# A three-layer cross-attention kernel on one core: fc2, its norm, the transposes of the normalised rows and layer 2's projections one step later in the slot

## The chip, the core and the metric

The kernel runs on one core of a Trainium2 chip. The metric is the device time of one execution in microseconds (us), the median of several runs.

## What is computed

Sixteen sequences of 256 rows and 256 features, 16 heads of 16 features. Cut to what matters here:

```python
x = cross_attention_block(x, ctx)          # "layer 0" and "layer 1" of the kernel, and the two-layer MLP
    mask0 = 1 - all(x == 0, axis=2)
    x1 = layernorm(x + mha(x, x, Wq1, Wk1, Wv1, mask0, causal=True))
    x2 = layernorm(x1 + mha(x1, ctx, Wq2, Wk2, Wv2, mask1, causal=False))
    z  = relu(x2 @ fc1_w.T + fc1_b) * mask0
    z  = (z @ fc2_w.T + fc2_b) * mask0
    x3 = layernorm(x2 + z)
out = cross_attention(x3, ctx, key_mask)   # "layer 2": its keys come from ctx, its queries from x3
    attn = softmax(where(key_mask, q @ k.T / 4, -inf))
    out  = layernorm(x3 + (attn @ v) @ Wo.T + bo)
```

Layer 2 multiplies its queries with keys of the context, so its keys and values do not wait for anything in the slot, while its queries wait for x3, the rows after the MLP and its norm.

## The kernel before the change

**Units and slots.** A unit `u` is one sequence in one layer. Units go in the order: four sequences through layer 0, the same four through layer 1, the same four through layer 2, and then the next group of four; 48 units in all. Time is cut into slots of 16 steps. In slot `s` unit `s` is projected (queries, keys, values), unit `s-1` has its row maxima taken (one head a step), unit `s-2` has its scores exponentiated from step 4 on (unit `s-3` in steps 0 to 3), unit `s-3` has its attention output transposed, divided, added to the residual and normalised, and unit `s-4`, if it is of layer 1, goes through fc2 and the norm behind it. So fc2 and layer 2's projections stand in the slots `s` whose own unit is of layer 2: four slots of every twelve, sixteen in all. In the first three of a group of four, unit `s-3` is of layer 1 (residual, norm, `x_T`, fc1); in the fourth it is of layer 2 (`z_T`, the output projection `wo`, residual, norm).

**The order.** It is written out by hand in `TASKS` (L75): for each step a list of tasks, each with the unit it works on (`since`, counted back from the slot) and the layers for which it is done. `slot_tasks` (L131) puts the step's maxima, scores and values products ahead of that list. Every engine walks the same sequence and runs its part of each task, so within one engine nothing overtakes, and a task that waits holds up what stands behind it on that engine.

**What a task is.** On TensorE: `maxima` writes bank `mb` (L649; two banks, so it waits until VectorE has reduced the head two steps back), `scores` writes `eb` (L681; waits for the exponentials of two heads back), `values` (V below, L697) runs at steps 1, 5, 9 and 13, `max_T` (L661) at step 0 turns the row maxima of the last unit and needs all sixteen reductions. The projections come in halves, `_a` and `_b`, of four fp32 or six fp16 matmuls each (L540, L548). `ffn_T` and `x_T` (L575) transpose the normalised rows `xn`; `o_T` (L707) transposes the attention output `oT`. They share three banks `pj` in rotation: a job waits until the job three places ahead of it has been taken out of its bank. In the fourth slot of a group that makes `wo` wait for the taking of the queries, and the next `max_T` for that of `z_T`.

On ScalarE: the exponentials (L812), `take_o1` copies `po` to `oT` (L817), the `_b` of a projection takes keys or queries out of the bank twice, as fp32 and as an fp16 high part (L793), `x_T` and `ffn_T` are taken with gain and bias (L823), fc1 with a ReLU (L842). On VectorE: one reduction per step (L949), the residuals (L977, L1002), the norm's statistics (L985 to L990), `scaled` writes `xn` (L1015), `divide` (L964, L967), `take_v` (L935), and `key_on` (L925, L927), which makes layer 2's column of ones for the softmax sum out of the key mask. On GpSimd: the inverse root (L463), the low fp16 part of queries and keys (L445), and gain and bias of the norms (L475 to L485). SyncE moves the high and low parts into the unit's `stack` (L365) and, last, for layer 2, the mask row (L373); the maxima of the next slot wait for all nine transfers.

Of the kernel before, what the change touches and what calls it, by code (L numbers as in the profile page):

```python
# [72 lines left out]
ANY = (0, 1, 2)  # L73

TASKS = {  # L75
    0: [("max_T", 2, ANY), ("keep_T", 1, (1,)), ("fc2_a", 4, (1,)), ("q_a", 0, (0,)), ("row_mask", 4, (0,))],
    1: [("take_v", 1, (0,)), ("fc2_b", 4, (1,)), ("mask0", 1, (0,)), ("ffn_residual", 4, (1,))],
    2: [("k_a", 0, (2,)), ("mask_row", 4, (0,)), ("q_a", 0, (1,))],
    3: [("ffn_norm", 4, (1,)), ("k_b", 0, (2,)), ("q_b", 0, (0,))],
    4: [("q_b", 0, (1,)), ("q0", 0, (1,)), ("ffn_scaled", 4, (1,))],  # L80
    5: [("last_values", 3, ANY), ("key_on", 0, (2,)), ("q0", 0, (0,)), ("take_o1", 3, ANY), ("k_a", 0, (1,))],
    6: [("ffn_T", 4, (1,)), ("o_T", 3, ANY), ("divide", 3, ANY), ("split_x", -1, (0,)), ("k_a", 0, (0,))],
    7: [("residual", 3, (1,)), ("k_b", 0, (1,)), ("q_a", 0, (2,)), ("q_b", 0, (2,)), ("k_b", 0, (0,)),
        ("residual", 3, (0,))],
    8: [("z_T", 3, (2,)), ("norm", 3, (0, 1))],
    9: [("v_a", 0, (2,)), ("e0", 0, (1,))],
    10: [("v_b", 0, (2,)), ("wo_a", 3, (2,)), ("take_v", 0, (2,)), ("scaled", 3, (1,)), ("wo_b", 3, (2,)),
        ("v_a", 0, (1,)), ("scaled", 3, (0,)), ("v_b", 0, (1,)), ("residual", 3, (2,))],
    11: [("take_v", 0, (1,)), ("e0", 0, (0,)), ("count", 0, (0, 1))],
    12: [("x_T", 3, (1,))],  # L90
    13: [("norm", 3, (2,)), ("keep_T", 0, (0,)), ("take_o0", 2, ANY), ("split_context", 2, (0,)),
        ("x_T", 3, (0,))],
    14: [("v_a", 0, (0,)), ("fc1_a", 3, (1,)), ("fc1_b", 3, (1,))],
    15: [("v_b", 0, (0,)), ("scaled", 3, (2,))],
}

JOBS_OF = {
# [1013 lines left out]
```

## Time and profile before

| | us |
|---|---|
| median of 3 runs | 1177.16 (1175.89 to 1180.21) |
| the profiled execution | 1177.39 |
| its span in the profile | 1175.0 |
| TensorE busy | 1059.5 (90%) |
| VectorE busy | 860.9 (73%) |
| ScalarE busy | 700.2 (60%) |
| GpSimd busy | 433.7 (37%) |

A busy TensorE is not TensorE at its peak: matmuls overlap and their ends are modelled, so what counts below is the time from one matmul's start to the next one's. In the timeline a row is a run of equal instructions; "x2" are two of them, the time is the run's, and a bracket at its end gives the idle time of the engine before it and what ended that. PEclk is the clock granted to TensorE, as a share of 2.4 GHz. A stretch of a slot is counted here from one `max_T` to the next.

### The profile page before, as it was taken

The page shows a single profiled execution, that of the slowest core. Times are in us where ns is not written, and L with a number is a line of the kernel's source. Part 1 is how long each engine was busy: PE and PEld are TensorE (multiplying, and loading weights), DVE is VectorE, ACT ScalarE, POOL GpSimd, SP SyncE. Part 2 cuts the span into 40 slices and gives each one's busy share as a digit, 9 for nine tenths or more (in the row PEclk, how much of TensorE's full clock was granted, in tenths as well). Part 3 has the DMA queues.
Part 4 walks back from the last instruction along what each step waited for, and adds up shares of the span by engine and source line. Part 5 has one row for each costly group of instructions (what it writes and reads, how often), then busy time and mean ns, then how long its engine had stood idle before and what let it go on. Part 6 is the DMA issues. An engine that isn't in the chain of part 4 may idle for free.

```text
span 1175.0 us, 26240 instructions
## 1 busy us (share of the span) xinstructions
PE 1059.5 (90%) x10112; PEld 752.0 (64%) x10112; DVE 860.9 (73%) x1948; ACT 700.2 (60%) x1400; POOL 433.7 (37%) x377
## 2 busy tenths in 40 slices
PE   3889999999999999999999999998999999998985
PEld 2567756666677766666677766665667775665642
DVE  2767886777777877776878778777777787777652
ACT  2346665666656666666665656656666565665553
POOL 3124444334233434443333434334323343444322
PEclk7799999999999999999999989999999998999998
DMA  7753332224434323233445333223444432323200
GB/s 151 160 87 52 62 58 38 38 46 82 84 81 86 63 38 56 37 52 59 83 86 88 57 60 51 38 37 55 86 79 92 78 53 38 55 42 51 38 20 18
DMA packets 82370, 74.50 MB, mean 63 GB/s; under 512 B 11668, under 2 KB 82116, under 8 KB 82116
## 3 DMA queue, kind: packets, MB, share of 16 engines
q1 hardware_dynamic: 82248, 72.83, 34.6%
q8 instruction: 81, 1.33, 0.6%
q14 instruction: 41, 0.34, 0.1%
HBM read 17.54 MB, written 4.20 MB: 19 GB/s over the span
## 4 chain that ended last, share of the span: by engine, by line
PE 50%; DVE 29%; DVEq 8%; issue 4%; DMA 4%; ACT 3%; SPq 1%; POOL 1%; ACTq 1%; POOLq 0%
PE pj L540 12%; DVE rowmax L949 11%; PE po L697 8%; DVEq L879 6%; PE pj L548 6%; PE mb L649 5%; PE eb L681 4%; PE pj L707 4%; DVE xn L1015 3%; DMA stack<-len_bias 3%; DVE y L977 2%; DVE keep L912 2%; DVE stats L985 2%; DVE blockmax L946 2%; ACT probs L812 1%
## 5 line engine op out<-in xcount | busy, mean ns | idle before, releaser
L812 ACT ACTIVATE probs<-eb 128x512 f32<-128x512 f32 (+1 forms) x768 | 418.7, 563 | 328.8 <-PE eb L681 185.6
L949 DVE TENSOR_REDUCE rowmax<-mb 128x2 f16<-128x512 f32 x512 | 338.7, 691 | 104.6 <-PE mb L649 94.5
L649 PE MATMUL mb<-stack 65*128 65x256 f16 x1024 | 200.8, 278 | 30.1 <-DVE rowmax L949 27.1
L681 PE MATMUL eb<-stack 66*128 66x256 f16 x1024 | 197.8, 275 | 5.4 <-DMA stack<-negmax 2.0
L445 POOL TENSOR_TENSOR hl<-qk,hl 128x512 f16<-128x512 f32 x96 | 113.7, 1184 | 237.1 <-ACTq L796 236.9
L697 PE MATMUL po<-probs,vt 128*32 128x256 f32 x3072 | 197.5, 376 | 1.0 <-ACT probs L812 1.0
L946 DVE TENSOR_REDUCE blockmax<-mb 128x3 f16<-128x384 f32 x256 | 138.0, 554 | 56.1 <-PE mb L646 51.5
L463 POOL TENSOR_TENSOR rstd<-var_eps,minus_half 128x2 f32<-128x2 f32 x64 | 44.9, 702 | 301.4 <-DVE var_eps L990 301.4
L649 PEld LDWEIGHTS mb<-stack 65*128 65x128 f16 x1024 | 84.0, 98 | 107.0 <-DVE rowmax L949 68.7
L697 PEld LDWEIGHTS po<-probs,vt 128*32 128x32 f32 x3072 | 81.4, 111 | 70.4 <-issue 29.9
L681 PEld LDWEIGHTS eb<-stack 66*128 66x128 f16 x1024 | 96.1, 99 | 27.3 <-ACT probs L812 10.7
L540 PE MATMUL pj<-xT,w_sb 128*128 128x256 f32 x384 | 99.1, 395 | 0.0
L475 POOL TENSOR_TENSOR x<-xn,rows_sb 128x512 f32<-128x512 f32 x48 | 61.1, 1272 | 51.6 <-DVEq L1019 51.6
L643 PE MATMUL mb<-stack 65*128 65x128 f16 x256 | 58.2, 227 | 22.7 <-DMA stack<-len_bias 15.1
L540 PEld LDWEIGHTS pj<-xT,w_sb 128*128 128x128 f32 x384 | 70.8, 198 | 9.7
L645 PE MATMUL mb<-stack 65*128 65x256 f16 x256 | 71.7, 280 | 0.0
L675 PE MATMUL eb<-stack 66*128 66x256 f16 x256 | 70.6, 276 | 0.4 <-ACT probs L812 0.4
L817 ACT COPY oT<-po 128x512 f32<-128x512 f32 x96 | 56.5, 588 | 19.4 <-PE po L697 19.4
L492 POOL TENSOR_TENSOR ctxm<-ctx_hl,mrow 128x1024 f16<-128x1024 f16 x16 | 34.2, 2138 | 85.9 <-ACTq L830 85.9
L1015 DVE TENSOR_SCALAR xn<-y,meanvar,rstd 128x256 f32<-128x256 f32 x128 | 59.9, 509 | 5.8 <-POOL rstd L463 5.8
L548 PE MATMUL pj<-x_hl,w_hl 128*128 128x256 f16 x384 | 56.9, 290 | 8.0 <-DVE w_hl L1042 8.0
L482 POOL TENSOR_TENSOR x<-x,rows_sb 128x512 f32<-128x512 f32 x48 | 61.5, 1282 | 6.9
(105 smaller groups left out, 1872.2 us busy)
## 6 DMA issues: line engine op xcount, KB each, us to landing
stack<-hl SPq DMA_DIRECT2D x384, 128.0 KB, 4.2
stage<-in_xT SPq DMA_DIRECT2D x16, 256.0 KB, 3.4
x<-in_x SPq DMA_DIRECT2D x16, 256.0 KB, 2.9
stage<-in_ctxT SPq DMA_DIRECT2D x16, 256.0 KB, 3.4
out_y<-xn SPq DMA_DIRECT2D x16, 256.0 KB, 2.2
rows_sb<-in_rows SPq DMA_DIRECT2D x1, 1408.0 KB, 8.2
w_sb<-in_weights SPq DMA_DIRECT2D x1, 1280.0 KB, 11.5
stack<-negmax SPq DMA_DIRECT2D x48, 8.0 KB, 1.8
```

What stands on the lines that cost most here:

```text
L445: pool.tensor_tensor(hl[u % 2][:, side, 1], qk[u % 2][:, side], hl[u % 2][:, side, 0], ALU.subtract).then_inc(lo_ready, 1)
L540: mm = pe.matmul(dst, lhs(k), rhs(k), start=(k == 0), stop=(k == KT - 1))
L548: mm = pe.matmul(dst, lhs(a, k), rhs(b, k), start=(n == 0), stop=(n == len(order_of_parts) - 1))
L645: pe.matmul(dst[:, P:3 * P], st[rws, 0, h, P:SEQ], st[rws, 1, h, :], start=True, stop=False)
L649: mm = pe.matmul(dst[:, t * SEQ:(t + 1) * SEQ], st[rws, 0, h, t * P:(t + 1) * P], st[rws, 1, h, :], start=True, stop=True)
L675: pe.matmul(dst[:, 0:SEQ], st[:, 1, h, 0:P], st[:, 0, h, :], start=True, stop=False)
L681: mm = pe.matmul(dst[:, t * SEQ:(t + 1) * SEQ], st[:, 1, h, t * P:(t + 1) * P], st[:, 0, h, :], start=True, stop=True)
L697: mm = pe.matmul(po[VW * j:VW * (j + 1), g % 2, lo:SEQ], vt[u % VTILES][:, t, HG * g + j, :], pr[:, j, t * SEQ:t * SEQ + SEQ - lo], start= ...
L812: act.activation(probs[g % 2][:, h % HG, 0:cols_used], eb[n % 2][:, 0:cols_used], ACT.Exp, scale=SCALE).then_inc(probs_ready, 1)
L946: dve.tensor_reduce(blocks[:, h, :], src[:, 0:3 * P].rearrange("p (b t) -> p b t", b=3), AX_X, ALU.max).then_inc(mb_free, 1)
L949: dve.tensor_reduce(most[:, :, h], src[:].rearrange("p (t k) -> p t k", t=ST), AX_X, ALU.max).then_inc(mb_free, 1)
L1015: a = dve.tensor_scalar(xn[:, t, :], y[:, t, :], meanvar[:, t, 0:1], rstd[:, t:t + 1], ALU.subtract, ALU.mult)
```

## The change

Only the table `TASKS` changes; no instruction is added or removed. `fc2_a`, `fc2_b`, its residual, `ffn_scaled` and `ffn_T` each go to the next step, and layer 2's keys and `x_T` of layer 1 too; the two halves of layer 2's queries go from step 7 to steps 8 and 9, its values from 9 and 10 to 10 and 11, `fc1_b` from 14 to 15, and `key_on` from 5 to 14. `ffn_norm` stays in step 3, behind the first half of the keys.

```diff
--- before.py
+++ after.py
@@ -73,25 +73,24 @@
 ANY = (0, 1, 2)
 
 TASKS = {
-    0: [("max_T", 2, ANY), ("keep_T", 1, (1,)), ("fc2_a", 4, (1,)), ("q_a", 0, (0,)), ("row_mask", 4, (0,))],
-    1: [("take_v", 1, (0,)), ("fc2_b", 4, (1,)), ("mask0", 1, (0,)), ("ffn_residual", 4, (1,))],
-    2: [("k_a", 0, (2,)), ("mask_row", 4, (0,)), ("q_a", 0, (1,))],
-    3: [("ffn_norm", 4, (1,)), ("k_b", 0, (2,)), ("q_b", 0, (0,))],
-    4: [("q_b", 0, (1,)), ("q0", 0, (1,)), ("ffn_scaled", 4, (1,))],
-    5: [("last_values", 3, ANY), ("key_on", 0, (2,)), ("q0", 0, (0,)), ("take_o1", 3, ANY), ("k_a", 0, (1,))],
-    6: [("ffn_T", 4, (1,)), ("o_T", 3, ANY), ("divide", 3, ANY), ("split_x", -1, (0,)), ("k_a", 0, (0,))],
-    7: [("residual", 3, (1,)), ("k_b", 0, (1,)), ("q_a", 0, (2,)), ("q_b", 0, (2,)), ("k_b", 0, (0,)),
-        ("residual", 3, (0,))],
-    8: [("z_T", 3, (2,)), ("norm", 3, (0, 1))],
-    9: [("v_a", 0, (2,)), ("e0", 0, (1,))],
-    10: [("v_b", 0, (2,)), ("wo_a", 3, (2,)), ("take_v", 0, (2,)), ("scaled", 3, (1,)), ("wo_b", 3, (2,)),
+    0: [("max_T", 2, ANY), ("keep_T", 1, (1,)), ("q_a", 0, (0,)), ("row_mask", 4, (0,))],
+    1: [("take_v", 1, (0,)), ("fc2_a", 4, (1,)), ("mask0", 1, (0,))],
+    2: [("fc2_b", 4, (1,)), ("mask_row", 4, (0,)), ("q_a", 0, (1,)), ("ffn_residual", 4, (1,))],
+    3: [("k_a", 0, (2,)), ("ffn_norm", 4, (1,)), ("q_b", 0, (0,))],
+    4: [("k_b", 0, (2,)), ("q_b", 0, (1,)), ("q0", 0, (1,))],
+    5: [("last_values", 3, ANY), ("ffn_scaled", 4, (1,)), ("q0", 0, (0,)), ("take_o1", 3, ANY), ("k_a", 0, (1,))],
+    6: [("o_T", 3, ANY), ("divide", 3, ANY), ("split_x", -1, (0,)), ("k_a", 0, (0,))],
+    7: [("ffn_T", 4, (1,)), ("residual", 3, (1,)), ("k_b", 0, (1,)), ("k_b", 0, (0,)), ("residual", 3, (0,))],
+    8: [("q_a", 0, (2,)), ("z_T", 3, (2,)), ("norm", 3, (0, 1))],
+    9: [("q_b", 0, (2,)), ("e0", 0, (1,))],
+    10: [("v_a", 0, (2,)), ("wo_a", 3, (2,)), ("scaled", 3, (1,)), ("wo_b", 3, (2,)),
         ("v_a", 0, (1,)), ("scaled", 3, (0,)), ("v_b", 0, (1,)), ("residual", 3, (2,))],
-    11: [("take_v", 0, (1,)), ("e0", 0, (0,)), ("count", 0, (0, 1))],
-    12: [("x_T", 3, (1,))],
-    13: [("norm", 3, (2,)), ("keep_T", 0, (0,)), ("take_o0", 2, ANY), ("split_context", 2, (0,)),
+    11: [("v_b", 0, (2,)), ("take_v", 0, (1, 2)), ("e0", 0, (0,)), ("count", 0, (0, 1))],
+    12: [],
+    13: [("x_T", 3, (1,)), ("norm", 3, (2,)), ("keep_T", 0, (0,)), ("take_o0", 2, ANY), ("split_context", 2, (0,)),
         ("x_T", 3, (0,))],
-    14: [("v_a", 0, (0,)), ("fc1_a", 3, (1,)), ("fc1_b", 3, (1,))],
-    15: [("v_b", 0, (0,)), ("scaled", 3, (2,))],
+    14: [("key_on", 0, (2,)), ("v_a", 0, (0,)), ("fc1_a", 3, (1,))],
+    15: [("fc1_b", 3, (1,)), ("v_b", 0, (0,)), ("scaled", 3, (2,))],
 }
 
 JOBS_OF = {
```

The line numbers of the changed file are smaller by one. Three places, in the instruction order of an engine:

ScalarE, a slot of layer 2, from the exponentials of steps 1 and following to the taking of `ffn_T`; `qk` and `hl` are the keys, `xT` is `ffn_T`. Before:

```order
L812 ACTIVATE probs<-eb 128x512 x3
L793 ACTIVATE qk<-pj,cols_sb 128x256 x2
L793 ACTIVATE hl<-pj,cols_sb 128x256 x2
L812 ACTIVATE probs<-eb 128x512 x2
L817 COPY oT<-po 128x512
L812 ACTIVATE probs<-eb 128x512
L823 ACTIVATE xT<-pj,cols_sb 128x256 x2
```

and after the change:

```order
L811 ACTIVATE probs<-eb 128x512 x4
L792 ACTIVATE qk<-pj,cols_sb 128x256 x2
L792 ACTIVATE hl<-pj,cols_sb 128x256 x2
L811 ACTIVATE probs<-eb 128x512
L816 COPY oT<-po 128x512
L811 ACTIVATE probs<-eb 128x512 x2
L822 ACTIVATE xT<-pj,cols_sb 128x256 x2
```

One exponential that stood between the keys and the copy to `oT` now stands ahead of the keys, and one more stands between `oT` and `xT`.

TensorE, the same slot, from `mb` and `eb` of step 6 to the queries (`pj<-xT,w_sb`). Before:

```order
L697 MATMUL po<-probs,vt 32x256 x8
L649 MATMUL mb<-stack 128x256 x2
L681 MATMUL eb<-stack 128x256 x2
L575 MATMUL pj<-ident,xn 128x128 x4
L707 MATMUL pj<-ident,oT 128x128 x8
L649 MATMUL mb<-stack 128x256 x2
L681 MATMUL eb<-stack 128x256 x2
L540 MATMUL pj<-xT,w_sb 128x256 x4
```

and after the change:

```order
L680 MATMUL eb<-stack 128x256 x2
L706 MATMUL pj<-ident,oT 128x128 x8
L648 MATMUL mb<-stack 128x256 x2
L680 MATMUL eb<-stack 128x256 x2
L574 MATMUL pj<-ident,xn 128x128 x4
L648 MATMUL mb<-stack 128x256 x2
L680 MATMUL eb<-stack 128x256 x2
L539 MATMUL pj<-xT,w_sb 128x256 x2
```

The transposes of `oT` stand ahead of those of `xn`, and between the latter and the queries there is only one pair of `mb` and `eb`.

VectorE, the last slot of a group of four, from the residual of layer 2 (before the change: from the reductions behind `divide`) to the scaling of the next rows (`y<-pj,x` is that residual, `vt<-pj,rows_sb` is `take_v`). Before:

```order
L949 TENSOR_REDUCE rowmax<-mb 128x2 x4
L935 SCALAR_TENSOR_TENSOR vt<-pj,rows_sb 128x16x16 x2
L1002 TENSOR_TENSOR y<-pj,x 128x512
L949 TENSOR_REDUCE rowmax<-mb 128x2 x3
L985 BN_STATS stats<-y 128x6 x2
L988 BN_AGGR meanvar<-stats 128x2 x2
L990 TENSOR_SCALAR var_eps<-meanvar 128x2
L949 TENSOR_REDUCE rowmax<-mb 128x2 x2
L1015 TENSOR_SCALAR xn<-y,meanvar,rstd 128x256 x2
```

and after the change:

```order
L1001 TENSOR_TENSOR y<-pj,x 128x512
L948 TENSOR_REDUCE rowmax<-mb 128x2
L934 SCALAR_TENSOR_TENSOR vt<-pj,rows_sb 128x16x16 x2
L948 TENSOR_REDUCE rowmax<-mb 128x2 x2
L984 BN_STATS stats<-y 128x6 x2
L987 BN_AGGR meanvar<-stats 128x2 x2
L989 TENSOR_SCALAR var_eps<-meanvar 128x2
L948 TENSOR_REDUCE rowmax<-mb 128x2
L924 TENSOR_SCALAR key_on<-key_i 128x2
L926 COPY vt<-key_on 128x32
L948 TENSOR_REDUCE rowmax<-mb 128x2
L1014 TENSOR_SCALAR xn<-y,meanvar,rstd 128x256 x2
```

`take_v` comes from ahead of the residual to behind the first reduction after it, and `key_on` with its copy comes in ahead of the slot's last reduction.

## Rows read from the trace of the kernel before

**Rows 1.** The page, part 4: the chain that ended last, by engine
```profile
PE 50%; DVE 29%; DVEq 8%; issue 4%; DMA 4%; ACT 3%; SPq 1%; POOL 1%; ACTq 1%; POOLq 0%
```

**Rows 2.** Stretches: us, busy of PE, PEld, DVE, ACT, POOL; PEclk, DMA share, GB/s
```profile
179.70:206.52 26.82, 24.72 (x197) 16.48 (x197) 19.06 (x44) 16.23 (x34) 11.03 (x10) 0.94 0.27 41
...
786.91:811.99 25.08, 22.92 (x195) 15.60 (x195) 18.86 (x43) 16.16 (x34) 11.05 (x10) 1.00 0.34 54
811.99:836.86 24.87, 22.44 (x194) 15.78 (x194) 18.14 (x40) 15.54 (x32) 7.36 (x7) 1.00 0.30 55
...
1091.75:1118.16 26.41, 23.80 (x194) 17.26 (x194) 18.44 (x40) 15.14 (x31) 6.23 (x6) 0.94 0.27 41
```

**Rows 3.** Timeline of TensorE, stretch 786.91 to 811.99: start, us, line, tiles
```profile
788.09 0.38 PE L649 MATMUL mb<-stack 65*128 65x256 f16 x2
...
789.62 1.13 PE L540 MATMUL pj<-w_sb,hT 128*128 128x256 f32 x4
790.59 0.39 PE L649 MATMUL mb<-stack 65*128 65x256 f16 x2
...
791.03 0.82 PE L548 MATMUL pj<-ctx_hl,w_hl 128*128 128x256 f16 x6
...
792.78 0.38 PE L649 MATMUL mb<-stack 65*128 65x256 f16 x2
...
796.78 0.66 PE L575 MATMUL pj<-ident,xn 128*128 128x128 f32 x4 [0.93 <-DVE xn L1015]
797.27 1.04 PE L707 MATMUL pj<-ident,oT 128*128 128x128 f32 x8
798.14 0.38 PE L649 MATMUL mb<-stack 65*128 65x256 f16 x2
...
800.44 0.38 PE L649 MATMUL mb<-stack 65*128 65x256 f16 x2
...
806.25 0.66 PE L575 MATMUL pj<-ident,xn 128*128 128x128 f32 x4 [0.69 <-DVE xn L1015]
807.09 0.39 PE L649 MATMUL mb<-stack 65*128 65x256 f16 x2 [0.18 <-DVE rowmax L949]
...
809.09 1.89 PE L540 MATMUL pj<-xT,w_sb 128*128 128x256 f32 x8
...
811.25 0.38 PE L649 MATMUL mb<-stack 65*128 65x256 f16 x2
```

**Rows 4.** Timeline of ScalarE, the same stretch
```profile
792.98 0.84 ACT L793 ACTIVATE qk<-pj,cols_sb 128x256 f32<-128x256 f32 x2
793.71 0.84 ACT L793 ACTIVATE hl<-pj,cols_sb 128x256 f16<-128x256 f32 x2
794.80 1.09 ACT L812 ACTIVATE probs<-eb 128x512 f32<-128x512 f32 x2 [0.24 <-issue]
795.77 0.59 ACT L817 COPY oT<-po 128x512 f32<-128x512 f32 x1
...
797.47 1.02 ACT L823 ACTIVATE xT<-pj,cols_sb 128x256 f32<-128x256 f32 x2 [0.61 <-PE pj L575]
```

**Rows 5.** Timeline of the SyncE queue, the same stretch
```profile
804.87 0.60 SPq L373 DMA_DIRECT2D stack<-key_bias  x1
```

**Rows 6.** Source line L373, the mask row into the stack: issue to landing
```profile
DMA to landing us min/median/max: 3.5/3.9/5.1
```

**Rows 7.** Timeline of VectorE, the same stretch
```profile
797.47 0.69 DVE L925 TENSOR_SCALAR key_on<-key_i 128x2 f32<-128x2 int32 x1
...
798.33 0.69 DVE L949 TENSOR_REDUCE rowmax<-mb 128x2 f16<-128x512 f32 x1
...
804.81 0.75 DVE L935 SCALAR_TENSOR_TENSOR vt<-pj,rows_sb 128x256 f32<-128x256 f32 x2
```

**Rows 8.** Timeline of GpSimd, the same stretch
```profile
796.85 1.29 POOL L475 TENSOR_TENSOR x<-xn,rows_sb 128x512 f32<-128x512 f32 x1 [0.60 <-DVEq L1019]
```

**Rows 9.** Timeline of VectorE, stretch 811.99 to 836.86
```profile
831.69 0.69 DVE L1002 TENSOR_TENSOR y<-pj,x 128x512 f32<-128x512 f32 x1 [1.04 <-PE pj L540]
```

## The prediction

> **What bounds the kernel now.** The page first: half of the chain of waits that ended last lies on TensorE, another 29% on VectorE [rows 1]. So time is lost where TensorE, which works strictly in order, stands still for another engine. The change touches only the sixteen slots of layer 2, so the view of stretches comes next: a stretch, from one `max_T` to the next, takes 25.08 us in the third slot of a group and 24.87 in the fourth, at full clock. Six of the sixteen show a granted clock of 0.94, which is a short piece at 1.2 instead of 2.4 GHz; the first and the last of these six stand in the rows. In the last one that costs 26.41 − 24.87 = 1.5 us [rows 2].
>
> Then the timeline of TensorE in one undisturbed stretch [rows 3]. From start to start, a pair of `mb` and `eb` takes 0.44 (790.59 to 791.03), a pair with V 1.53 (788.09 to 789.62), half of fc2 0.97, half of the keys 0.66 (two halves and one pair from 791.03 to 792.78), the transposes of `xn` 0.49, those of `oT` 0.87, half of fc1 or of the queries 0.86 (809.09 to 811.25 is two halves and a pair). Twelve pairs, four pairs with V, two halves of fc2, four of keys and values, two transposes of `xn`, one of `oT` and four halves of queries and fc1 make 5.28 + 6.12 + 1.94 + 2.64 + 0.98 + 0.87 + 3.44 = 21.3. The other 25.08 − 21.3 = 3.8 us are `max_T` itself (0.2) and waits. The two large waits carry their releaser: `ffn_T` at 796.78 and `x_T` at 806.25 wait for `xn` from VectorE, 0.93 and 0.69 us of idle time, and `mb` at 807.09 comes 0.35 after `x_T` could have let it go. These are what a later step for the transposes can remove.
>
> **The change, part by part.** I follow a stretch in the new order, counted from the end of the second half of the keys, called E.
>
> *First three slots, removed.* `ffn_T` now follows two steps after `ffn_scaled`, `x_T` three after `scaled`. Both `xn` are then done over 1 us before TensorE gets there, so both waits and their followers go.
>
> *First three slots, added at `o_T`.* ScalarE begins to take the keys 0.20 after their last matmul (792.78 to 792.98 [rows 3, 4]) and is free 1.82 later (794.80), an exponential takes 0.49 (two from 794.80 to 795.77), the copy to `oT` 0.59 [rows 4]. In the old order two steps stand between the keys and `o_T`, and `ffn_T` besides. Now `oT` is done at E + 0.20 + 1.82 + 0.49 + 0.59 = E + 3.10. TensorE has a pair with V and a pair to do, 1.53 + 0.44 = 1.97. `o_T` waits for 1.1 us, for ScalarE in place of VectorE.
>
> *Added at the queries.* `o_T` used to lie between `ffn_T` and its use; now only one pair does. The taking starts 0.20 after `ffn_T` and lasts 1.02 (797.47 [rows 4]), against 0.44 of cover: 0.06 for the signal added, 0.84 us. *At fc1* the same: `x_T` in step 13, fc1 in step 14, one pair of cover, 0.84 us. *At step 12*, 0.3: the exponential that `eb` needs stands behind the taking of the queries (0.20 + 1.82 + 0.60 + 0.06 = 2.7 against 2.4 of TensorE's work).
>
> So the waits become 1.1 + 0.84 + 0.84 + 0.3, with `max_T`'s 0.2 3.3 in place of 3.8. `max_T` itself comes without delay, since fc1's second half now covers the last reduction. I take 0.45 us per stretch, since some hundredths of delay go with every hand-over, twelve times: **−5.4**. In the slot ahead of a group, where only `x_T` and fc1 move, a wait for a reduction behind `x_T`'s old place stays, and I count nothing there.
>
> *The stack's DMAs.* The queries' two halves go by a step and two steps, and eight transfers and a mask row follow them on SyncE's queue. The old order had the queries done at 800.44 and the mask row issued at 804.87, 4.43 later [rows 3, 5]; it lands 3.9 after that in the median, 3.5 to 5.1 [rows 6]. That was 808.8, and the next slot's maxima start at 811.25: 2.5 us to spare. In the new order the queries end at E + 9.4 (`o_T` at 3.10, then 0.87, a pair 0.44, `ffn_T` 0.49, a pair and the wait 1.28, 0.86, a pair with V 1.53, 0.86), the row lands at E + 17.8 (17.4 to 19.0), and the next maxima can start at E + 17.8 (from the queries' end two pairs with values 2.2, a pair and its wait 0.74, a pair with V 1.53, `x_T` 0.49, then 1.28 until fc1 can start, and 2.16 for fc1 with a pair). The reserve is gone; I take 0.2 us per stretch (bounds 0 and 1.1): **+2.4**.
>
> *Fourth slot of a group.* It has no residual, `x_T` or fc1 for layer 1. It gets the same waits at `o_T` and at the queries, and two more. `wo` uses the bank in which the queries lie; the queries end only 1.10 ahead of it now, and their taking needs 0.20 + 1.57 + 0.06 (1.57 from 792.98 to the end of `hl`, 794.55 [rows 4]), so `wo` waits for 0.7. E is 6.3 after `max_T` (0.2 for itself, three pairs 1.32, one with V 1.53, fc2 1.94, keys 1.32), the queries end 9.4 + 0.49 later (`z_T` is between), and `wo` 1.83 + 1.73 behind that: 19.8 after `max_T`. In the old order it ended about 0.2 ahead of `y`, which starts at 831.69 [rows 9], so 19.5 after `max_T`. From there to the next `max_T`, 5.4 us, VectorE was the bound without a gap: residual, three reductions, statistics, two reductions. Into this chain the change puts `take_v`, about 0.7 (0.75 busy at 804.81), and `key_on` with its copy, 0.86 from 797.47 to 798.33 [rows 7]. The next `max_T` comes at 19.8 + 5.4 + 0.7 + 0.86 = 26.8 in place of 24.87: 1.9 us, four times, **+7.6**. The bounds are 0.3 (both inserts are absorbed) and 2.1 us.
>
> How long `key_on` takes is open. Two elements per partition took 0.69 us, and it ended at 798.16 while GpSimd's product ran from 796.85 to 798.14 [rows 7, 8]: it looks held up by that. The Trainium skill (GPSIMD Engine Reference, 1. Specifications) says that GpSimd and VectorE share their SBUF interfaces, with contention for some of VectorE's modes; the trace agrees. By that rule `key_on` would take about 0.3 with its copy in the fourth slot, where GpSimd has no product at that time, and the sum would be 4 × 0.55 = 2.2 lower, an estimate. In the other three slots it comes under GpSimd's four products and would be longer, in front of a reduction that is not due for another microsecond. I stay with the row.
>
> *The clock.* The falls come where TensorE has stood still for `ffn_T` or `x_T`, and cost some 1.5 each [rows 2]. The new waits are single and shorter, but the fourth slot's end gets a long one. I take five falls in place of six: **−1.5**.
>
> **Sum:** −5.4 + 2.4 + 7.6 − 1.5 = +3.1 on 1177.39, the profiled execution, which lies 0.2 above the median: **1180.5 us**. About 0.5%, 5.9 us, is what a measurement of this kernel can tell from no change.
>
> **Rivals.**
> 1. *Slower: the mask row lands late.* At the late bound of [rows 6] it lands at E + 19.0, and the next maxima wait 1.1 us in twelve stretches: 13.2 in place of 2.4, **1191**. It decides from a landing time of 4.0 us on; each 0.1 beyond costs 1.2. For it: no reserve is left. Against it: the median is below that.
> 2. *Faster: the clock holds.* Without its longest waits TensorE keeps 2.4 GHz in all sixteen: −9.0 in place of −1.5. With no wait for the mask row the sum is −5.4 + 7.6 − 9.0 = −6.8, **1171**; with the lower bound of the fourth slots, 1.2 in place of 7.6, it is −13.2, 1164. For it: the waits that preceded falls are gone. Against it: what comes in place is hardly shorter in sum.
> 3. *The loss of the fourth slot is absorbed* by the slot behind it, which has waits of its own: 3.1 − 7.6 = −4.5, **1173**. Against it: those waits follow from TensorE's and VectorE's own order and move along.
>
> **Chances.** Forecast 0.50, with a range of its own of 1174 to 1186; rival 1 0.22, rival 2 0.16, rival 3 0.12. Faster by over 0.5% (below 1171) are two thirds of rival 2 and a third of rival 3, with a tail of the forecast 0.16; slower by over 0.5% (above 1183) is most of rival 1 and a quarter of the forecast, 0.32; the rest, 0.52, lies within 0.5%. Eight in ten lie between 1168 and 1191, which leaves out the far half of rival 2 and what of rival 1 goes beyond its price.
>
> **What would show it.** In the profile after: `ffn_T` and `x_T` wait no longer for `xn`; `o_T` waits about 1.1 for `oT`, the queries and fc1 about 0.8 each for `xT`; the first three stretches of a group take 24.5 to 25.0; the fourth takes 26 to 27, with `take_v` and `key_on` in VectorE's chain ahead of `max_T`; the mask row lands within 0.3 of the next maxima. The prediction is wrong if `o_T` starts without waiting, if the fourth stretch stays at 25, or if the mask row comes 1 us late.

## The result and the profile after

The changed kernel takes **1183.7 us** (median of 20 runs, 1175.4 to 1194.6), the kernel before 1175.1 (20 runs beside them): a ratio of 1.0076, 95% interval 1.0047 to 1.0105. The prediction was 1180.5, 1168 to 1191. As a change that is +8.6 us, where the forecast had +3.1: it had started from 1177.39, 2.3 us above the median of these 20 runs. The profiled execution took 1184.76 with a span of 1182.5. Ratios, here and below, leave out the few runs that are over 1.5% above the fastest of their kernel, among them the 1194.6 here and two of the six runs of experiment 2.

The chain that ended last, in the page of after, against [rows 1]:

```profile
PE 60%; DVE 16%; ACT 10%; DMA 5%; DVEq 4%; issue 3%; SPq 2%; ACTq 1%; POOL 0%; POOLq 0%
```

VectorE has lost 13 points, ScalarE has won 7. The stretches of after (us, busy PE, PEld, DVE, ACT, POOL, then PEclk): the third slot of a group, the fourth, and the slot behind it:

```profile
788.21:813.22 25.01, 22.67 (x195) 15.68 (x194) 19.09 (x43) 16.11 (x35) 11.02 (x10) 1.00 0.32 54
813.22:839.70 26.48, 22.60 (x196) 15.85 (x195) 17.49 (x40) 15.94 (x34) 7.36 (x7) 1.00 0.27 51
839.70:863.25 23.55, 22.36 (x195) 14.70 (x195) 16.77 (x36) 13.30 (x25) 6.70 (x6) 0.93 0.41 80
```

Against [rows 2] the first three stretches of a group hardly moved: the seven of them that are at full clock in both profiles (24.99 to 25.64 before, 24.90 to 25.45 now) differ by −0.19 to +0.32, in the mean by −0.05. The fourth went from 24.81 to 24.88 (26.41 in the last group, where the clock fell) to 26.47 in all four groups, the slot ahead of a group from 22.27 to 22.46 where it is at full clock in both. None of the sixteen shows a granted clock below 0.99 any more, where six did; instead the slots behind two of the first three fourth ones do (0.93, the last of these rows), and the end of the kernel, from the last `max_T` on, does so more than before. In these two executions the sixteen stretches even come to less, 406.8 in place of 410.2, since their six falls are gone; the 7.5 us between the two spans lie outside them, most of it in falls of the clock. The end of the kernel in the same columns, of after and then of before:

```profile
1139.67:1182.50 42.83, 27.92 (x176) 15.14 (x176) 8.31 (x26) 13.68 (x26) 9.00 (x8) 0.63 0.06 19
```

```profile
1137.15:1175.00 37.85, 21.95 (x176) 12.41 (x176) 8.32 (x26) 13.66 (x26) 9.01 (x8) 0.84 0.06 22
```

TensorE in the third stretch, timeline of after, against [rows 3]:

```profile
797.52 1.09 PE L706 MATMUL pj<-ident,oT 128*128 128x128 f32 x8 [0.92 <-ACT oT L816]
...
798.89 0.60 PE L574 MATMUL pj<-ident,xn 128*128 128x128 f32 x4
...
800.65 1.13 PE L539 MATMUL pj<-xT,w_sb 128*128 128x256 f32 x4 [0.72 <-ACT xT L822]
801.62 0.39 PE L648 MATMUL mb<-stack 65*128 65x256 f16 x2
...
803.16 1.13 PE L539 MATMUL pj<-xT,w_sb 128*128 128x256 f32 x4
804.12 0.38 PE L648 MATMUL mb<-stack 65*128 65x256 f16 x2
...
808.54 0.66 PE L574 MATMUL pj<-ident,xn 128*128 128x128 f32 x4
...
810.31 1.13 PE L539 MATMUL pj<-xT,w_sb 128*128 128x256 f32 x4 [0.67 <-ACT xT L822]
```

The waits are the ones that were foretold: none at `ffn_T` (798.89) and `x_T` (808.54), one for ScalarE at `o_T`, the queries and fc1. But a half of the queries, run by itself, takes 0.97 from its start to the next `mb` (800.65 to 801.62, 803.16 to 804.12), where the sum had 0.86.

The fourth stretch, TensorE's timeline of after at `wo`:

```profile
831.48 1.97 PE L539 MATMUL pj<-w_sb,zT_sb 128*128 128x256 f32 x8 [0.65 <-ACT hl L792]
833.28 0.38 PE L648 MATMUL mb<-stack 65*128 65x256 f16 x2
...
838.86 0.38 PE L648 MATMUL mb<-stack 65*128 65x256 f16 x2 [1.35 <-DVE rowmax L948]
```

and VectorE's, from the residual to `max_T` at 839.70, against [rows 9]:

```profile
833.55 0.69 DVE L1001 TENSOR_TENSOR y<-pj,x 128x512 f32<-128x512 f32 x1 [2.87 <-PE pj L539]
834.16 0.69 DVE L948 TENSOR_REDUCE rowmax<-mb 128x2 f16<-128x512 f32 x1
834.76 0.75 DVE L934 SCALAR_TENSOR_TENSOR vt<-pj,rows_sb 128x256 f32<-128x256 f32 x2
835.42 1.29 DVE L948 TENSOR_REDUCE rowmax<-mb 128x2 f16<-128x512 f32 x2
...
838.62 0.16 DVE L924 TENSOR_SCALAR key_on<-key_i 128x2 f32<-128x2 int32 x1
838.86 0.20 DVE L926 COPY vt<-key_on 128x32 f32<-128x32 f32 x1
838.95 0.69 DVE L948 TENSOR_REDUCE rowmax<-mb 128x2 f16<-128x512 f32 x1
```

`wo` waits for the queries' taking. `take_v` stands ahead of the reductions for which TensorE's next maxima wait 1.35, and `key_on` ahead of the last reduction, which `max_T` needs. `key_on` is shorter than in the sum, 0.33 with its copy (838.62 to 838.95) in place of 0.86, and `wo` ends later, 20.06 after `max_T` (813.22 to 833.28) in place of 19.8. The mask row is issued in the third stretch at 808.56, 20.35 after its `max_T`, where it was 17.96 (804.87 in [rows 5]), and takes a median of 3.9 again, as in [rows 6]; the source line, after, with what waited for it (us, times):

```profile
  PEld mb L648: 9.5, 12
  PE mb L648: 0.5, 2
...
DMA to landing us min/median/max: 3.1/3.9/4.4
```

The landings of the trace stand 0.04 to 0.2 ahead of the next slot's maxima in all twelve first, second and third stretches; in seven of them it is 0.04 to 0.05, which is the distance wherever these maxima wait for the landing (experiment 9). So TensorE and the mask row bound these stretches about level, and the three with the longest transfers (4.15 to 4.44) are the three longest, 25.30 to 25.45.

### The profile page after: what moved, and what is told of

Its sections match the earlier page's. It is cut to its first block, busy times and chain, and to the rows that moved or that the text cites. A ratio compares the mean times of both kernels' runs of the same rounds, so it can differ in the third digit from the quotient of the medians.

```text
span 1182.5 us, 26240 instructions
## 1 busy us (share of the span) xinstructions
PE 1059.5 (90%) x10112; PEld 750.4 (63%) x10112; DVE 859.2 (73%) x1948; ACT 699.0 (59%) x1400; POOL 433.1 (37%) x377
## 4 chain that ended last, share of the span: by engine, by line
PE 60%; DVE 16%; ACT 10%; DMA 5%; DVEq 4%; issue 3%; SPq 2%; ACTq 1%; POOL 0%; POOLq 0%
PE pj L539 14%; PE po L696 10%; PE pj L547 8%; PE mb L648 7%; PE eb L680 6%; DVE rowmax L948 5%; PE pj L706 4%; DMA stack<-len_bias 3%; DVEq L878 3%; ACT probs L811 3%; ACT xT L822 3%; DVE keep L911 2%; DVE blockmax L945 2%; PE pj L574 2%; PE eb L674 1%
## 5 line engine op out<-in xcount | busy, mean ns | idle before, releaser
L948 DVE TENSOR_REDUCE rowmax<-mb 128x2 f16<-128x512 f32 x512 | 343.6, 692 | 125.5 <-PE mb L648 114.6
L648 PE MATMUL mb<-stack 65*128 65x256 f16 x1024 | 200.5, 277 | 25.3 <-DVE rowmax L948 23.5
L648 PEld LDWEIGHTS mb<-stack 65*128 65x128 f16 x1024 | 87.3, 99 | 92.3 <-DVE rowmax L948 46.3
L539 PE MATMUL pj<-xT,w_sb 128*128 128x256 f32 x384 | 107.8, 404 | 20.1 <-ACT xT L822 19.5
L539 PEld LDWEIGHTS pj<-xT,w_sb 128*128 128x128 f32 x384 | 66.8, 194 | 41.3 <-ACT xT L822 29.1
L706 PE MATMUL pj<-ident,oT 128*128 128x128 f32 x384 | 53.6, 285 | 18.9 <-ACT oT L816 18.8
```

Of the source, the lines that this page charges most:

```text
L539: mm = pe.matmul(dst, lhs(k), rhs(k), start=(k == 0), stop=(k == KT - 1))
L648: mm = pe.matmul(dst[:, t * SEQ:(t + 1) * SEQ], st[rws, 0, h, t * P:(t + 1) * P], st[rws, 1, h, :], start=True, stop=True)
L706: mm = pe.transpose(dst[:, g * P:(g + 1) * P], oT[:, g, t * P:(t + 1) * P], ident[:])
L948: dve.tensor_reduce(most[:, :, h], src[:].rearrange("p (t k) -> p t k", t=ST), AX_X, ALU.max).then_inc(mb_free, 1)
```

## The experiments

Times are medians, beside runs of the kernel before on the same chip (1172.8 to 1174.7). "At equal clock" takes out the granted clock, which differs from run to run: over all runs 0.01 less of it went with 8.6 us more within a kernel, and the figure is what is left against the kernel before (residual 2.0 us per run). By it the changed kernel is at +5.9 us, and experiments 1 to 12 are at +4.2, +23.5, −8.6, +12.3, +3.2, −10.8, −8.9, +5.5, +5.8, −1.7, −11.8 and −23.3. Lines of the edits are cut behind the tasks that matter.

**1. `key_on` back in step 5.**

```diff
-    5: [("last_values", 3, ANY), ("ffn_scaled", 4, (1,)),
-    14: [("key_on", 0, (2,)), ("v_a", 0, (0,)), ("fc1_a", 3, (1,))],
+    5: [("last_values", 3, ANY), ("key_on", 0, (2,)), ("ffn_scaled", 4, (1,)),
+    14: [("v_a", 0, (0,)), ("fc1_a", 3, (1,))],
```

> The changed kernel with key_on back in step 5. Theory 1 (the loss is VectorE's chain at the end of a group's fourth slot, and the wait of wo): the fourth stretch falls from 26.47 to between 25.6 and 25.9, the first three stay at 24.9 to 25.1, and the time is 2 to 4 us below the changed kernel's 1183.7. Theory 2 (the loss is the granted clock alone): the fourth stretch matters only by the falls behind it, and the time goes with the mean granted clock, not with the stretch. Theory 3 (the mask row lands late): nothing changes, 1183.7.

1181.7 us, ratio 1.0058 (1.0025 to 1.0091). The fourth stretch is 26.17 in place of 26.47, a smaller fall than was expected: `key_on` was worth 0.30 there, not 0.86. The first three stay at 24.9 to 25.5, so in them `key_on`'s new place is worth nothing in the changed kernel.

**2. `x_T` and fc1's second half later, alone.**

```diff
-    12: [("x_T", 3, (1,))],
+    12: [],
-    13: [("norm", 3, (2,)),
+    13: [("x_T", 3, (1,)), ("norm", 3, (2,)),
-    14: [("v_a", 0, (0,)), ("fc1_a", 3, (1,)), ("fc1_b", 3, (1,))],
-    15: [("v_b", 0, (0,)),
+    14: [("v_a", 0, (0,)), ("fc1_a", 3, (1,))],
+    15: [("fc1_b", 3, (1,)), ("v_b", 0, (0,)),
```

> The kernel before with only x_T a step later and fc1's second half in step 15. Theory 1: the wait of x_T for xn (0.85) and the 0.35 behind it go, a wait of fc1 for the taking of x_T (0.85) comes, and the two halves apart cost 0.2: the first three stretches 24.9 to 25.1 where they had 25.05, the fourth 24.87 as before, the time as before within 3 us. If the transposes' wait were simply hidden by a step more, the first three would fall to 23.9 and the time by 13 us.

1212.1 us, ratio 1.0288 (1.0236 to 1.034), the largest miss of the series: the first three take 26.57 to 26.63 at full clock and 27.9 to 30.8 where it fell, in place of 24.9 to 25.1. TensorE's timeline, third stretch, and VectorE's (the granted clock is 0.94 in this one; the second stretch, at full clock, has the same two waits, 1.52 and 0.67):

```profile
824.68 0.39 PE L649 MATMUL mb<-stack 65*128 65x256 f16 x2 [1.52 <-DVE rowmax L949]
828.00 1.13 PE L540 MATMUL pj<-xT,w_sb 128*128 128x256 f32 x4 [0.67 <-ACT xT L823]
```

```profile
822.41 0.74 DVE L935 SCALAR_TENSOR_TENSOR vt<-pj,rows_sb 128x256 f32<-128x256 f32 x2
823.07 0.72 DVE L1015 TENSOR_SCALAR xn<-y,meanvar,rstd 128x256 f32<-128x256 f32 x2
823.93 1.89 DVE L949 TENSOR_REDUCE rowmax<-mb 128x2 f16<-128x512 f32 x3
```

Without `x_T` in its way, the `mb` of step 13 waits instead, for a reduction that stands behind `take_v` and `xn` in VectorE's order. The wait at `x_T` was VectorE's lateness as a whole; moving one task past it moves the wait to the next, and fc1's own wait (0.67) comes on top. So does a wait of fc2 at the head of the next slot, 0.28 for the later half of fc1; the changed kernel has none there, since fc2 goes a step later too.

**3. The values a step later, alone.**

```diff
-    9: [("v_a", 0, (2,)), ("e0", 0, (1,))],
+    9: [("e0", 0, (1,))],
-    10: [("v_b", 0, (2,)), ("wo_a", 3, (2,)), ("take_v", 0, (2,)), ("scaled", 3, (1,)),
+    10: [("v_a", 0, (2,)), ("wo_a", 3, (2,)), ("scaled", 3, (1,)),
-    11: [("take_v", 0, (1,)),
+    11: [("v_b", 0, (2,)), ("take_v", 0, (1, 2)),
```

> The kernel before with only layer 2's values and take_v a step later. Theory 1: take_v enters VectorE's chain behind the residual in the fourth slot, 24.87 becomes 25.5 to 25.6; in the first three scaled then stands ahead of take_v, xn comes 0.7 earlier and the wait of x_T shrinks by as much, 25.05 becomes 24.4 to 24.6: in sum 12 x -0.55 + 4 x 0.7 = -4 us. If VectorE's chain did not set the end of the fourth slot, that stretch would stay at 24.87.

**1167.1 us**, ratio 0.9936 (0.9903 to 0.997): 0.6% faster. The third and the fourth stretch, same columns as above:

```profile
778.62:803.02 24.40, 22.70 (x194) 15.64 (x194) 18.84 (x43) 16.04 (x34) 11.04 (x10) 1.00 0.35 55
803.02:827.94 24.92, 22.40 (x195) 15.71 (x195) 18.06 (x40) 15.49 (x32) 7.35 (x7) 1.00 0.33 55
```

The first three lose 0.67, all of `take_v` (0.66 from 804.81 to 805.47 in the kernel before), which now stands behind the scaling that `x_T` waits for. In the fourth `take_v` costs its 0.67 ahead of `max_T`, and `v_b`, now behind `wo`, gives 0.66 back, so the expected 25.5 to 25.6 did not come.

**4. The front alone: fc2, its norm, `ffn_T`, keys and queries later; values, `key_on`, `x_T`, fc1 in the old places.**

```diff
-    6: [("ffn_T", 4, (1,)), ("o_T", 3, ANY),
-    7: [("residual", 3, (1,)), ("k_b", 0, (1,)), ("q_a", 0, (2,)), ("q_b", 0, (2,)),
+    6: [("o_T", 3, ANY),
+    7: [("ffn_T", 4, (1,)), ("residual", 3, (1,)), ("k_b", 0, (1,)),
+    8: [("q_a", 0, (2,)), ("z_T", 3, (2,)),
+    9: [("q_b", 0, (2,)), ("v_a", 0, (2,)),
...
```

> The kernel before with only fc2, its norm, ffn_T, the keys and the queries moved (values, key_on, x_T and fc1 in their old places). Theory 1: the wait of ffn_T for xn (1.1) and the 0.6 around it go; o_T waits 1.1 for ScalarE's copy, the queries 0.88 for the taking of ffn_T, their halves apart cost 0.2, and eb waits 0.25 behind the taking of the queries; x_T keeps its 0.85 and 0.35: the first three stretches 25.5 to 26.0. In the fourth wo hardly waits, since both halves of the values lie ahead of it: 25.0 to 25.3. The time is 6 to 12 us above before. If the later step of ffn_T hid its wait, the first three would be at 23.9 to 24.2 and the time 10 us below before.

1183.1 us, ratio 1.0091 (1.0054 to 1.0129); 25.76 in the first three, 25.95 in the fourth (24.87 before). TensorE's waits in the third stretch:

```profile
800.77 1.09 PE L707 MATMUL pj<-ident,oT 128*128 128x128 f32 x8 [0.92 <-ACT oT L817]
803.53 0.39 PE L649 MATMUL mb<-stack 65*128 65x256 f16 x2 [0.78 <-DVE rowmax L949]
...
811.49 0.66 PE L575 MATMUL pj<-ident,xn 128*128 128x128 f32 x4 [0.56 <-DVE xn L1015]
```

`o_T`'s wait for ScalarE is new, and VectorE's lateness is still there behind it (0.78 and 0.56): here the later front gains nothing and loses 0.7 in the first three slots and 1.1 in the fourth. For the fourth 25.0 to 25.3 was expected: `wo` waits for nothing, but it ends 20.51 after `max_T` where it was 19.43.

**5. `key_on` back, and `take_v` of the fourth slot behind the last reduction (in the changed kernel); 6. the same for `take_v` in experiment 3's kernel; 7. that, and the fourth slot's norm behind the last reduction too.** Of the edits, the rule that picks the slot, and the rows of experiment 6, then of 7:

```diff
+            if task == "take_v" and layer_of(u) == 2 and (seq_of(u) == GROUP - 1) != (step == 15):
+                continue
-    15: [("v_b", 0, (0,)), ("scaled", 3, (2,))],
+    15: [("v_b", 0, (0,)), ("take_v", 0, (2,)), ("scaled", 3, (2,))],
```

```diff
-    13: [("norm", 3, (2,)), ("keep_T", 0, (0,)),
+    13: [("keep_T", 0, (0,)),
-    15: [("v_b", 0, (0,)), ("take_v", 0, (2,)), ("scaled", 3, (2,))],
+    15: [("v_b", 0, (0,)), ("norm", 3, (2,)), ("take_v", 0, (2,)), ("scaled", 3, (2,))],
-    2: [("k_a", 0, (2,)),
+    2: [("scaled", 4, (2,)), ("k_a", 0, (2,)),
...
```

> The changed kernel with key_on back in step 5, and in the fourth slot of a group take_v in step 15, behind the last reduction, so that neither stands between the residual and max_T. Theory (the fourth stretch's loss is a sum of wo's later start, take_v and key_on): 26.47 - 0.67 - 0.33 = 25.4 to 25.6, with 0.65 of wo's delay left; the first three stay at 24.9 to 25.1; the pause of 1.5 us at the next slot's first maxima shrinks to about 0.7, and the slots behind a fourth (24 and 36) are back at 21.6 and 21.9. Time 1175 to 1180. Rival (behind wo TensorE's own order is the bound by now, VectorE's inserts are hidden): the fourth stays at 26.1 or more, time as with key_on back alone, 1182.

> The kernel before with layer 2's values one step later, and in the fourth slot of a group take_v in step 15, behind the last reduction. Theory (take_v costs its 0.67 in VectorE's chain from the residual to max_T, and v_b behind wo gives 0.66): the fourth stretch goes from 24.9 to 24.2 to 24.4, the first three stay at 24.4, the slots behind a fourth lose their falls of the clock: 1161 to 1165. Rival (another bound stands close behind): the fourth stays at 24.7 to 24.9 and the time at 1167.

> As the run before, and the statistics of layer 2's norm move from step 13 to behind the last reduction of step 15, its scaling to step 2 of the next slot; max_T does not depend on either. Theory (the fourth stretch is bound by VectorE's chain from the residual to max_T): the chain loses another 1.5 us, until TensorE's own order bounds it: the fourth 23.4 to 23.9, time 2 to 4 us below that of the run before; the three slots behind, where layer 2's rows are also normalised, change by less than 0.3. Rival (the chain is bound by TensorE's order already): the fourth as in the run before, and the reductions at the next slot's start, now later by the statistics, cost 0.5 to 1 in the slot behind it.

Experiment 5: 1177.0 us, ratio 1.0043 (1.001 to 1.0077); the fourth 25.56 to 25.66. So of the 1.60 lost there in the changed kernel `key_on` was 0.30, `take_v` 0.57, and 0.73 is left; `wo`'s later end is 0.63 of that by the traces (20.06 after `max_T` against 19.43). Experiment 6: 1164.9 us, ratio 0.9939 (0.9904 to 0.9974); fourth 24.31. Experiment 7: 1165.9, ratio 0.994 (0.9909 to 0.9971); fourth 23.72 to 23.78. The fourth stretches shrink as expected, the time does not: the first projection of the next slot (`pj<-x_hl`) needs the bank that `take_v` has to empty. TensorE's timeline behind `max_T`, of 6 and of 7:

```profile
831.20 0.28 PE L663 MATMUL pj<-ident,rowmax 128*16 128x128 f16 x2
831.93 0.81 PE L550 MATMUL pj<-x_hl,w_hl 128*128 128x256 f16 x6 [0.45 <-DVE vt L937]
```

```profile
832.31 0.28 PE L665 MATMUL pj<-ident,rowmax 128*16 128x128 f16 x2
834.45 1.44 PE L552 MATMUL pj<-x_hl,w_hl 128*128 128x256 f16 x6 [1.86 <-DVE vt L939]
```

That projection starts 0.73 and 2.14 after `max_T`, where it was 0.21: 0.5 and 1.9 us are given back there, and 0.5 in experiment 5 as well (22.13 in the slots behind, at full clock, where the kernel before has 21.64). It is the second half of the rival of experiment 7, which had 0.5 to 1. The clock's part of these expectations failed: the slots behind the fourth had falls in all three kernels.

**8. Halves together in the changed kernel; 9. the changed kernel with `x_T` and fc1 in their old places.**

```diff
-    8: [("q_a", 0, (2,)), ("z_T", 3, (2,)),
-    9: [("q_b", 0, (2,)), ("e0", 0, (1,))],
+    8: [("q_a", 0, (2,)), ("q_b", 0, (2,)), ("z_T", 3, (2,)),
+    9: [("e0", 0, (1,))],
-    14: [("key_on", 0, (2,)), ("v_a", 0, (0,)), ("fc1_a", 3, (1,))],
-    15: [("fc1_b", 3, (1,)),
+    14: [("key_on", 0, (2,)), ("v_a", 0, (0,))],
+    15: [("fc1_a", 3, (1,)), ("fc1_b", 3, (1,)),
```

```diff
-    12: [],
-    13: [("x_T", 3, (1,)), ("norm", 3, (2,)),
-    14: [("key_on", 0, (2,)), ("v_a", 0, (0,)), ("fc1_a", 3, (1,))],
-    15: [("fc1_b", 3, (1,)),
+    12: [("x_T", 3, (1,))],
+    13: [("norm", 3, (2,)),
+    14: [("key_on", 0, (2,)), ("v_a", 0, (0,)), ("fc1_a", 3, (1,)), ("fc1_b", 3, (1,))],
+    15: [
```

> The changed kernel with both halves of layer 2's queries in step 8 and both halves of fc1 in step 15. Theory (a half by itself takes 0.97 in place of 0.86 behind another matmul form, and the queries' late end is what makes wo and the mask row late): the first three stretches 24.4 to 24.7, the fourth 25.8 to 26.1, the mask row lands over 1 us ahead of the next maxima; time 1176 to 1180. Rival (the halves' 0.97 does not come from their being apart; the waits only shift): the first three stay at 24.9 to 25.0 and the fourth at 26.4.

> The changed kernel with x_T back in step 12 and both halves of fc1 in step 14. Theory (VectorE is no longer late at x_T in the changed kernel, so moving x_T and fc1 later saves nothing there and costs fc1's wait of 0.83 and 0.2 for halves apart; but the queries' late end makes the mask row's landing the bound): TensorE by itself would be at 23.9 to 24.2, the next slot's first maxima wait 0.6 to 1 for the landing, and the first three stretches stay at 24.7 to 24.9; the fourth 26.47. Rival (the landing is no bound): first three 23.9 to 24.2, time 1171 to 1174. Other rival (x_T still waits for xn): 25.0 to 25.5, slower than the changed kernel.

Experiment 8: 1186.9 us, ratio 1.0114 (1.006 to 1.0168). Its fourth stretch fell to 25.49, below what was expected, since `wo` no longer waits; but the first three are at 25.30, a miss. GpSimd's timeline, and VectorE's at the same place:

```profile
807.94 1.16 POOL L444 TENSOR_TENSOR hl<-qk,hl 128x512 f16<-128x512 f32 x1 [3.61 <-ACTq L795]
809.05 0.70 POOL L462 TENSOR_TENSOR rstd<-var_eps,minus_half 128x2 f32<-128x2 f32 x1
```

```profile
809.79 0.73 DVE L1014 TENSOR_SCALAR xn<-y,meanvar,rstd 128x256 f32<-128x256 f32 x2 [1.06 <-POOL rstd L462]
```

With `q_b` ahead of `norm` in the list, GpSimd's low part of the queries stands ahead of the inverse root and waits 3.6 us for the queries, and VectorE, `x_T` and the reductions wait behind it. That the change splits the queries over steps 8 and 9 is what keeps the root ahead.

Experiment 9: 1187.3 us, ratio 1.0103 (1.006 to 1.0146), the first three 24.8 to 25.3, as in the changed kernel. TensorE's timeline at the next slot's first maxima, and of the mask row's source line those that waited for it:

```profile
812.54 0.38 PE L680 MATMUL eb<-stack 66*128 66x256 f16 x2
814.00 0.39 PE L648 MATMUL mb<-stack 65*128 65x256 f16 x2 [1.08 <-DMA stack<-key_bias]
```

```profile
  PE mb L648: 11.5, 12
```

TensorE is done 1.1 us sooner and waits for the mask row's landing in all twelve stretches, 11.5 us in all; `x_T`, in its old place, no longer waits for `xn`. So the late queries set a bound by way of the stack's transfers, and in the changed kernel the later `x_T` and fc1 only fill TensorE's time up to it: they neither gain nor lose.

**10. `key_on` in step 14 in the first three slots, alone; 11. that with the values of experiment 3.**

```diff
+            if task == "key_on" and (seq_of(u) < GROUP - 1) != (step == 14):
+                continue
-    14: [("v_a", 0, (0,)),
+    14: [("key_on", 0, (2,)), ("v_a", 0, (0,)),
```

> The kernel before with nothing changed but key_on: in the first three slots of a group in step 14. Theory (VectorE's piece from xn to x_T bounds the first three stretches): 25.07 - 0.7 to 0.85 = 24.2 to 24.4 in the first three, 24.9 in the fourth, 1164 to 1168. Rival (TensorE's waits bound them, as the prediction took it, and key_on is hidden beside ffn_T and o_T): 25.0 to 25.1 and 1173 to 1176.

> The kernel before with layer 2's values one step later, and in the first three slots of a group key_on in step 14 (in the fourth it stays in step 5). Theory (in the first three slots VectorE works without a gap from the first xn to the reduction behind x_T, so what is taken out of that piece, take_v 0.67 and key_on with its copy 0.86, comes off the stretch, until TensorE's own order bounds it): 24.40 - 0.7 to 0.85 = 23.5 to 23.8 in the first three, 24.9 in the fourth; 1157 to 1161. Rival (TensorE's order or the mask row's landing bounds the stretch by now): 24.2 to 24.4, 1165 to 1167.

Experiment 10: 1173.3 us, ratio 0.9985 (0.9952 to 1.0018); the first three 24.87. Experiment 11: 1166.6 us, ratio 0.9915 (0.9883 to 0.9948); the first three 24.20. Both show 0.2 in place of the expected 0.7 to 0.85. Where the rest went stands in VectorE's timeline of experiment 10, and in GpSimd's:

```profile
799.49 0.64 DVE L992 TENSOR_SCALAR var_eps<-meanvar 128x2 f32<-128x2 f32 x1
```

```profile
798.96 1.15 POOL L447 TENSOR_TENSOR hl<-qk,hl 128x512 f16<-128x512 f32 x1 [2.78 <-ACTq L798]
```

`var_eps` took 0.17 in the kernel before. VectorE came to it earlier, and so under GpSimd's low part of the queries, which held it until 800.11. The two reciprocals `rden` take 0.54 in place of 0.36, as the second now waits for TensorE's `o_T`.

**12. Experiment 11's kernel, with GpSimd's low part of the keys behind the gain and bias of `ffn_scaled`.** The keys' high part goes on its way as before.

```diff
-    5: [("last_values", 3, ANY), ("key_on", 0, (2,)),
+    5: [("last_values", 3, ANY), ("k_low", 0, (2,)), ("key_on", 0, (2,)),
-                        "k_b": lambda u: low_part(u, 1),
+                        "k_low": lambda u: low_part(u, 1), "k_b": lambda u: low_part(u, 1) if layer_of(u) < 2 else None,
```

> As the run with the values one step later and key_on in step 14, and on GpSimd the low part of layer 2's keys (hl, 1.15 us) is worked out behind the gain and bias of ffn_scaled instead of right behind the inverse root, so that it does not run while VectorE scales xn. Theory (the first half of xn, 1.23 us, is held up by GpSimd's product beside it; without that it takes 0.41 as the second half does, and VectorE's piece up to x_T starts 0.8 earlier): ffn_T waits 0.1 to 0.2 instead of 0.9, the first three stretches go from 24.20 to 23.4 to 23.7, the fourth from 24.91 to 24.2 to 24.9; 1152 to 1158. Rival (xn is long for another reason, such as its wait for rstd): 1.2 us and 24.2 stay, 1166.

**1157.6 us**, ratio **0.9848** (0.9804 to 0.9891; 6 runs): the fastest of all, and faster than both kernels of the case. VectorE's scaling ahead of `ffn_T` in the kernel before, and here:

```profile
795.17 1.55 DVE L1015 TENSOR_SCALAR xn<-y,meanvar,rstd 128x256 f32<-128x256 f32 x2 [0.28 <-POOL rstd L463]
```

```profile
785.88 0.73 DVE L1017 TENSOR_SCALAR xn<-y,meanvar,rstd 128x256 f32<-128x256 f32 x2 [0.28 <-POOL rstd L465]
```

and the third and fourth stretch of this kernel:

```profile
777.63:801.11 23.48, 22.71 (x195) 15.71 (x195) 18.40 (x43) 15.91 (x34) 11.01 (x10) 1.00 0.37 58
801.11:825.30 24.19, 22.49 (x195) 15.70 (x195) 17.32 (x40) 15.35 (x32) 7.36 (x7) 1.00 0.29 56
```

The same two instructions take 0.73 in place of 1.55 (1.56 in experiment 11) once GpSimd's product does not run beside them, `ffn_T` no longer waits, and every stretch of layer 2 loses 0.7.

## Why the prediction was right or wrong

The time lay inside the range, 3 us above the forecast. The change itself was +8.6 us (+5.9 at equal clock) and not +3.1, so part of that nearness is luck: the kernel before ran below the execution that the sum started from. The 1.0076 is just beyond the half per cent that counts as no change, though its interval reaches below it, so the outcome fell into "slower", which had 0.32, and the likeliest of the three, "no change", is not what happened. By its steps:

*The waits in the new order: right.* `o_T` waits for `oT` (0.92 by the row, 1.09 from `eb` to `o_T` beyond their usual distance; foretold 1.1), queries and fc1 0.88 and 0.83 in the same count (foretold 0.84 each), step 12 0.2 (0.3), `wo` 0.82 (0.7). Counted from E (794.44 in the third stretch) the queries end at 9.7 (9.4), the mask row lands at 18.2 (17.8), and the next maxima start 0.04 behind it.

*"Removed" in the first three slots: right in sign, wrong in cause.* The prediction took the waits at `ffn_T` and `x_T` as two waits of TensorE that a later place removes. They are one: VectorE works without a gap from the first `xn` to the reductions behind `x_T`. The window of the kernel before (us, then busy PE, PEld, DVE as the third):

```profile
796.32:807.10 10.78, 9.46 (x77) 6.74 (x77) 10.03 (x27) 6.76 (x15) 5.20 (x5) 1.00 0.61 94
```

10.03 of 10.78 us are busy and the longest pause in it is 0.14. Moving TensorE's tasks cannot shorten that (experiments 2 and 4: slower). Work has to go out of the piece, and the sum gave no value in these slots to the two tasks that do: in the kernel before, `take_v` is worth −0.67 (experiment 3) and `key_on` −0.21 (experiment 10). In the changed kernel VectorE has pauses again (0.48, 0.88 and 0.60 us in the third stretch), and what bounds it is what the prediction summed for the new order, TensorE's waits and, level with them, the mask row. The effects of the single moves do not add up to it: the front's +0.70 (experiment 4), `take_v` and `key_on` give 25.06 + 0.70 − 0.67 − 0.21 = 24.88, near the 24.9 to 25.45 of the changed kernel (foretold 24.5 to 25.0), but that leaves out the +1.55 of experiment 2, the kernel with just these three moves (experiment 9) waits for the mask row, and `key_on` back in its place changes nothing (experiment 1). So the term, with the mask row's, was −0.25 a stretch and measured −0.05 (−0.6 us in place of −3.0).

*Halves by themselves.* The sum had 0.86 for each half of queries and fc1; apart, they take 0.97. Together (experiment 8) the queries take 1.83, apart 1.94. [rows 3] held that price: the halves of fc2, each by itself, take 0.97 there.

*The fourth slot: right in place, two lengths wrong against each other.* 26.47 against the foretold 26.8: +6.4 us in place of +7.6. The 1.60 per stretch part into `key_on` 0.33 by the trace and 0.30 by experiment 1 (foretold 0.86), `take_v` 0.66 and 0.57 (0.7), and `wo`'s later end 0.63 by the trace, with 0.73 left by experiment 5 (foretold 0.3, as 19.8 against 19.5). Of `wo`'s excess the queries' halves are 0.22; that it offsets a part of `key_on`'s is luck. Here the prediction "stayed with the row" of `key_on`. The Trainium skill (GPSIMD Engine Reference, 1. Specifications) has GpSimd and VectorE share their SBUF interfaces, and by that rule the prediction had 0.3 for `key_on` and its copy. The trace agrees: `key_on` itself takes 0.16 in the fourth slot, where GpSimd has no product, and 0.76 in the first three, under one. The Trainium skill limits the contention there to some kinds of VectorE instructions; here the reductions take 0.69 to 0.70 with and without a product beside them.

*The slot ahead of a group:* counted at nothing, measured +0.19 in the two that are at full clock in both profiles, four times +0.8 us.

*The clock: wrong sign.* Foretold: five falls in place of six, −1.5. In the sixteen stretches of layer 2 there were none, which would have been −9, but falls came up behind the fourth stretch, at the end and in slots that the change leaves alone. The mean granted clock of the runs is 0.9642 ± 0.0015 (20 runs) against 0.9686 ± 0.0005 (90 runs of the kernel before, beside the experiments), which at 8.6 us per 0.01 is +3.8.

Together −0.6 + 6.4 + 0.8 + 3.8 = +10.4; the medians differ by 8.6 to 9.3, and at equal clock the changed kernel is 5.9 us slower, against −0.6 + 6.4 + 0.8 = 6.6 from the stretches: about 1 us is not accounted for. Of the rivals, the mask row's late landing is real (experiment 9), but it mostly takes up what the rest would have given; only the three longest transfers made their stretches longer. That the clock holds was true of the sixteen stretches alone. That the fourth slot's loss is absorbed by the slot behind was not seen in the changed kernel; the opposite happened in experiments 5 to 7, where a gain in the fourth was taken back behind it.

*The falls behind the fourth slots.* Over the kernels whose values stand a step later (the changed one and experiments 1, 3, 5 to 9, 11, 12) 23 of 30 slots behind the first three fourth stretches have a granted clock of 0.93 or less in their profiles; over the four others (the kernel before, experiments 2, 4, 10) 1 of 12. How long TensorE stands still around that `max_T` goes with it. In the four others it is one pause of 0.70, and 1.01 in the one slot with a fall. With `take_v` between the residual and the last reductions it is 1.36; in experiments 5 and 6 it is two pauses, of 0.74 to 0.83 and of 0.35 to 0.45, and in experiment 7 one of 1.86. The maxima ahead of `max_T`, in the kernel before and in experiment 3, which moves nothing but the values and `take_v`:

```profile
836.33 0.38 PE L649 MATMUL mb<-stack 65*128 65x256 f16 x2 [0.69 <-DVE rowmax L949]
```

```profile
827.41 0.38 PE L649 MATMUL mb<-stack 65*128 65x256 f16 x2 [1.36 <-DVE rowmax L949]
```

So it was the new place of `take_v` that lengthened the pause, by 0.67. The prediction saw that the fourth slot's end gets a long one, and counted one fall less all the same. That the pause brings the falls is argued from their going together: no run changes the pause alone, and 7 of the 30 slots have none. In experiment 12 falls took back some 6 us of what the stretches gave (−23.3 us at equal clock, −17.2 beside its own runs of the kernel before). Why a fall comes behind one of these pauses and not behind the next stays open.

## What to carry to other kernels

Where a strictly ordered engine waits twice in one stretch for the same other engine, look first whether that engine works without a gap between the two waits; if so, only work taken out of that piece shortens it, and moving the waiting tasks moves the wait. Before a list is reordered, follow each moved task on every engine that has a part of it: the split of a query into two steps decided here when GpSimd's root could run. A short instruction that is long in the trace wants a look at what GpSimd does beside it; moving GpSimd's product was worth more than every move of TensorE's tasks.

## What the hardware showed that was not expected

Small VectorE instructions are held to about the end of a GpSimd product that runs beside them: `key_on` 0.16 or 0.76, `var_eps` 0.17 or 0.64, the first half of `xn` 0.41 or 1.23, while reductions out of the banks are not (0.69 to 0.70 in both cases). In the kernel before all sixteen `key_on` end 0.02 us behind such a product, and the sixteen long halves of `xn` 0.15. An instruction that is moved out of such a product can put another one under it, so that 0.86 us taken away gave 0.2.
